# Separate buffers, another order of heads and of Wo's halves in the last attention units, and another split of the last token tile, in an eight-core cross-attention block

**Profile.** One profiled execution on the slowest core, in us unless ns is written; L12 is line 12 of the kernel. 1 busy time (PEld: TensorE's weight loads), 2 busy tenths in 40 slices (PEclk: granted clock), 3 DMA queues, 4 the chain that ended last, 5 costly groups with the idle time before them and its releaser, 6 DMA issues.

```text
span 275.9 us, 4199 instructions; the slowest of 8 cores (270.7 to 275.9 us)
## 1 busy us (share of the span) xinstructions
PE 243.7 (88%) x1378; PEld 184.2 (67%) x1378; DVE 204.4 (74%) x350; ACT 197.8 (72%) x407; POOL 147.7 (54%) x176
## 2 busy tenths in 40 slices
PE   8299998999999999999999896785999788956895
PEld 8278786797798788787887774564887634424342
DVE  0782688889899879797979876265566389997944
ACT  1263688978979778789788974487467599991560
POOL 0394407737249368469768255179433057661650
PEclk9869999999999999999999999797999999995599
DMA  6995244656518423322431009018000000000003
GB/s 146 296 286 132 76 153 125 205 170 192 189 40 305 135 97 114 115 83 90 149 104 38 0 2 362 18 38 328 19 1 0 2 0 0 0 0 2 0 0 152
DMA packets 14069, 28.73 MB, mean 104 GB/s; under 512 B 1632, under 2 KB 1760, under 8 KB 13536
## 3 DMA queue, kind: packets, MB, share of 16 engines
q1 hardware_dynamic: 14048, 28.47, 31.9%
HBM read 27.41 MB, written 1.05 MB: 103 GB/s over the span
## 4 chain that ended last, share of the span: by engine, by line
PE 57%; DVE 22%; ACT 9%; issue 4%; DMA 3%; POOL 2%; SPq 0%; ACTq 0%; DVEq 0%
PE banks L1030 12%; PE banks L1115 8%; PE banks L1074 6%; PE banks L1023 6%; PE banks L1083 6%; PE banks L1229 6%; PE banks L1097 4%; PE banks L1098 4%; DMA ct_raw<-in_ctx_t 3%; DVE conv L957 3%; DVE ptL L800 3%; DVE banks L952 3%; ACT probs L548 3%; DVE chunk_max L966 3%; PE banks L1048 2%
## 5 line engine op out<-in xcount | busy, mean ns | idle before, releaser
L445 POOL TENSOR_SCALAR probs<-probs,inv_sum 128x512 f32<-128x512 f32 x64 | 43.9, 698 | 65.1 <-DVE inv_sum L795 65.1
L548 ACT ACTIVATE probs<-banks,neg_max 128x512 f32<-128x512 f32 x64 | 43.7, 695 | 6.9 <-DVE neg_max L790 6.7
L556 ACT CAST ptH<-banks 128x512 fp32r<-128x512 f32 x64 | 34.6, 591 | 18.9 <-PE banks L1083 10.9
L800 DVE TENSOR_TENSOR ptL<-banks,ptH 128x512 fp32r<-128x512 f32 x64 | 41.0, 682 | 9.3 <-ACT ptH L556 8.7
L790 DVE TENSOR_REDUCE neg_max<-banks 128x2 f32<-128x1024 f32 x32 | 38.6, 1215 | 3.1 <-PE banks L1074 3.1
L1083 PE MATMUL banks<-consts,probs 128*128 128x128 f32 x256 | 34.1, 274 | 4.1 <-DVE ptL L800 4.1
L1083 PEld LDWEIGHTS banks<-consts,probs 128*128 128x128 f32 x256 | 29.1, 140 | 10.3 <-issue 5.6
L1097 PE MATMUL banks<-ptH,vHL 128*128 128x512 f32 x64 | 26.9, 420 | 1.5 <-DVE context L808 1.3
L488 POOL TENSOR_TENSOR conv<-conv,left_tap 128x511 f32<-128x511 f32 x15 | 19.0, 1269 | 15.7 <-DVE conv L957 15.7
L1098 PE MATMUL banks<-ptL,vHL 128*128 128x512 f32 x64 | 26.0, 406 | 0.0
L1115 PE MATMUL banks<-acts,cH 128*128 128x512 f32 x64 | 22.0, 417 | 3.1 <-DVE acts L882 3.1
(11 more groups left out here) (130 smaller groups left out, 583.2 us busy)
## 6 DMA issues: line engine op xcount, KB each, us to landing
prep<-in_w SPq DMA_DIRECT2D x48, 256.0 KB, 3.0
stage<-in_wk SPq DMA_DIRECT2D x8, 256.0 KB, 4.1
stage<-in_wq SPq DMA_DIRECT2D x8, 256.0 KB, 4.0
stage<-in_wv SPq DMA_DIRECT2D x8, 256.0 KB, 3.6
stage<-in_wo SPq DMA_DIRECT2D x8, 256.0 KB, 4.3
act_out<-in_w SPq DMA_DIRECT2D x2, 1024.0 KB, 7.2
act_q<-in_w SPq DMA_DIRECT2D x2, 1024.0 KB, 7.4
x_sb<-in_x SPq DMA_DIRECT2D x2, 512.0 KB, 6.6
```

The source lines that it names most:

```text
L445: pool.tensor_scalar(tile, tile, inv_sum[:, u % 2, q:q + 1], 1.0, ALU.mult, ALU.mult).then_inc(probs_done, 1)
L548: act.activation(probs[:, u % 2, q], scores[:, u % 2, q], ACT.Exp, bias=neg_max[:, u % 2, q:q + 1], accum_out=row_sum[:, u % 2, q:q + 1]). ...
L556: act.copy(pt_tile(ptH, u, q), turned[:, q]).then_inc(pt_high, 1)
L800: dve.tensor_tensor(pt_tile(ptL, u, q), turned[:, q], pt_tile(ptH, u, q).bitcast(F32), ALU.subtract).then_inc(pt_low, 1)
```

**Timings so far.**

| | before |
|---|---|
| time, median of 3 runs | 278.11 us (277.69 to 279.06) |
| profiled execution | 277.7 us |
| its span on the slowest core | 275.9 us (cores 270.7 to 275.9) |
| mean granted TensorE clock, slowest core | 0.949 |
| busy: PE, DVE, ACT, POOL | 243.7, 204.4, 197.8, 147.7 us |

**Reference program.**

```python
def reference(x, ctx, g_xattn, g_ffn, Wq, bq, Wk, bk, Wv, bv, Wo, w1, conv_w, conv_b, w2):
    # x, ctx: (8, 512, 512); 16 heads of 64; w1: (2048, 512); w2: (512, 2048)
    Q, K, V = layernorm(x) @ Wq.T + bq, ctx @ Wk.T + bk, ctx @ Wv.T + bv      # per head
    context = softmax(Q @ K.T / 8) @ V
    x = x + tanh(g_xattn) * (context @ Wo.T)
    h = bit_linear(layernorm(x), w1)              # rounded tokens, ternary weights
    h = silu(depthwise_conv1d(h, conv_w, conv_b)) # three taps along the sequence
    return x + tanh(g_ffn) * bit_linear(h, w2)
```

**Modification.** Four things. Exponentials of units 30 and 31 go to the buffer of weight pieces, turned values of unit 28 to parts of Wo's buffers, whose halves change places. Head 13 is weighed ahead of head 12 and in another bank, heads 14 and 15 in halves of the queries, with products of Wo between them. GpSimd writes the first four high parts of Wo; the last scores against qH come ahead of those against qL. The last token tile is centred apart from its scaling, rounded on VectorE, and two chunks' hidden values are computed for the first three tiles ahead of it.

```diff
-WAKE, WARM = 24, 20
+WAKE, WARM = 24, 10
-WO_LOWS, WO_BY_POOL = {29: (0, 1), 31: (2, 3)}, 4
+WO_LOWS, WO_BY_POOL = {29: (0, 1, 2), 31: (3,)}, 4
+WO_HIGHS_AT = 27
+EARLY, EARLY_TOKENS = 2, 3
...
-        token_acc = [banks[:, b] for b in (6, 0, 1, 2)]
+        token_acc = [banks[:, b] for b in (0, 1, 2, 6)]
...
-        woH = acts[:, 0:2].rearrange("p a c s -> p (a c) s")
-        woL = acts[:, 2:4].rearrange("p a c s -> p (a c) s")
+        woH = acts[:, 2:4].rearrange("p a c s -> p (a c) s")
+        woL = acts[:, 0:2].rearrange("p a c s -> p (a c) s")
...
+            late_probs = prep[:, 0:4].rearrange("p (a q) s -> p a q s", a=2)
...
             if kind == "O":
-                return NTASKS
+                return nth("Q", NP - 1)
...
+        def probs_tile(u, q):
+            return late_probs[:, u % 2, q] if u >= UNITS - 2 else probs[:, u % 2, q]
+        def pt_apart(pt):
+            return (woH if pt is ptH else woL)[:, 6:8].rearrange("p a (b k) -> p (a b) k", b=2)
         def pt_tile(pt, u, q):
+            if u == UNITS - 4:
+                return pt_apart(pt)[:, :, q * P:(q + 1) * P]
...
+        def weighed(h):
+            return {H - 4: H - 2, H - 3: H - 3}.get(h, h + 1)
         def head_bank(h):
-            return banks[:, 3] if h == H - 1 else head_out
+            return {H - 1: banks[:, 3], H - 3: proj}.get(h, head_out)
...
+            def split_wo_high(n):                      # GpSimd
+                i = NWO + n
+                pool.wait_ge(stage_in[i % STAGES], 16 * (i // STAGES + 1))
+                pool.wait_ge(task_done, last_reader(i))
+                pool.wait_ge(weight_high, i)
+                pool.tensor_scalar(woH[:, n], stage[:, i % STAGES], 1.0, 1.0, ALU.mult, ALU.mult).then_inc(weight_high, 1)
...
+                if u == WO_HIGHS_AT:
+                    for n in range(WO_BY_POOL):
+                        split_wo_high(n)
+                    context_low(5)
+                if u == UNITS - 3:
+                    pool.wait_ge(task_done, NTASKS)
...
+            t = TC - 1
+            pool.wait_ge(rstd2_done, TC)
+            pool.wait_ge(centred, 1)
+            pool.tensor_scalar(conv[:, CONV_BUFS - 1], xn[:, t], rstd[:, t:t + 1], 1.0, ALU.mult, ALU.mult).then_inc(deviations, 1)
...
             def exponentials(u):                       # ScalarE
-                wait(act, turned_done, 2 * u - 2)
+                if u < UNITS - 2:
+                    wait(act, turned_done, 2 * u - 2)
+                else:
+                    act.wait_ge(w1_even, W1_PIECES // 2)
...
             def turned_high(u):
-                    if u % 4 < 2 and q == 0:
+                    if u == UNITS - 4 and q == 0:
+                        act.wait_ge(task_done, nth("Q", NP - 1))
+                    elif u == UNITS - 3 and q == 0:
+                        act.wait_ge(pv_done, weighed(H - 3))
+                    elif u == UNITS - 2 and q == 0:
+                        act.wait_ge(pv_done, weighed(H - 4))
+                    elif u % 4 < 2 and q == 0:
...
-            upper_rows(11)
             exponentials(27)
             high_part("Q", NP - 1)
+            upper_rows(11)
+            turned_high(26)
             context_high(5)
-            turned_high(26)
...
-            split_wo(0)
-            split_wo(1)
             turned_high(28)
             exponentials(30)
-            upper_rows(12)
             turned_high(29)
             exponentials(31)
+            turned_high(30)
             upper_rows(13)
-            turned_high(30)
-            split_wo(2)
             turned_high(31)
-            split_wo(3)
+            upper_rows(12)
             context_high(6)
-            upper_rows(14)
             split_wo(4)
             split_wo(5)
+            upper_rows(14)
             upper_rows(15)
...
-            round_tokens(3)
...
-            add_context(12)                            # VectorE
             turned_low(29)
             inverse_sum(31)
+            turned_low(30)
             add_context(13)
-            turned_low(30)
             turned_low(31)
-            add_context(14)
+            add_context(12)
             split_wo_low(4)
             split_wo_low(5)
+            add_context(14)
             add_context(15)
...
+            def last_token_step():
+                t = TC - 1
+                steps, col = tile_chain[t % 2], slice(t, t + 1)
+                dve.tensor_scalar(xn[:, t], x_sb[:, t], mean_var[:, t, 0:1], None, ALU.subtract).then_inc(centred, 1)
+                dve.wait_ge(centred, 1)
+                steps.then(dve.tensor_reduce(up_max[:, col], xn[:, t], AX_X, ALU.max, apply_absolute_value=True))
+                wait_apart(dve, rstd2_done, TC)
+                steps.then(dve.tensor_scalar(up_max[:, col], up_max[:, col], rstd[:, col], None, ALU.mult))
+                steps.then(dve.tensor_scalar(up_step[:, col], up_max[:, col], QUANT_EPS, 1 / 127, ALU.max, ALU.mult))
+                steps.then(dve.reciprocal(up_inv[:, col], up_step[:, col]), apart=True)
+                dve.wait_ge(deviations, 1)
+                steps.then(dve.tensor_scalar(xn[:, t], conv[:, CONV_BUFS - 1], up_inv[:, col], ROUND, ALU.mult, ALU.add))
+                dve.tensor_scalar(xq[:, t], xn[:, t], ROUND, None, ALU.subtract).then_inc(last_xq_done, 1)
+                dve.tensor_scalar(up_gain[:, col], up_step[:, col], w_mean[:, 0:1], None, ALU.mult).then_inc(up_gain_done, 1)
...
+            def score_keys_first(i):                   # TensorE: as score(i), its products with qL last
...
+                pe.wait_ge(task_high, nth("Q", pair))
+                for step in ((qH, kH, 0), (qH, kL, 1)), ((qL, kH, 2),):
+                    if step[0][2] == 2:
+                        pe.wait_ge(task_low, nth("Q", pair))
...
+            def weigh_half(h, half, parts):            # as weigh, for 256 of the 512 queries
...
+            def weigh_apart(h):
+                pe.wait_ge(pt_high, 2 * UNITS - 2)
+                pe.wait_ge(pt_low, 2 * UNITS - 2)
+                pe.wait_ge(context_done, H - 2)
+                weigh_half(h, 0, (pt_apart(ptH), pt_apart(ptL)))
+                weigh_half(h, 1, (ptH[:, :, 0, 256:512], ptL[:, :, 0, 256:512])).then_inc(pv_done, 1)
+            def weigh_last(half):
+                h, units = H - 1, UNITS - 2 if half == 0 else UNITS
+                pe.wait_ge(exp_done, 2 * UNITS)
+                pe.wait_ge(pt_high, 2 * units)
+                pe.wait_ge(pt_low, 2 * units)
...
-            score(14)
+            score_keys_first(14)
             turn(27)
             project("V", NP - 1)
             score(15)
             turn(28)
+            weigh(13)
+            turn(29)
             weigh(12)
-            turn(29)
-            weigh(13)
             turn(30)
-            wo_pairs(0, (0, 1))
+            weigh_last(0)
+            wo_pairs(0, (0,))
             turn(31)
-            weigh(14)
-            weigh(15)
-            wo_pairs(0, (2, 3, 4, 5, 6))
+            weigh_apart(14)
+            wo_pairs(0, (1,))
+            weigh_last(1)
+            wo_pairs(0, (2, 3, 4, 5))
+            wo_pairs(0, (6,))
...
             turn_tokens(2)
+            pe.wait_ge(xqT_done, EARLY_TOKENS)
+            for f in range(EARLY):
+                hidden_of(f, slice(0, EARLY_TOKENS * P))
             for _ in range(WARM):
...
             for f in range(FC):
-                for c in range(DC):
-                    mm = pe.matmul(hidden(f), w1q[:, c, f * P:(f + 1) * P], xqT[:, c], start=(c == 0), stop=(c == DC - 1))
-                mm.then_inc(up_done, 1)
+                hidden_of(f, slice(EARLY_TOKENS * P if f < EARLY else 0, S)).then_inc(up_done, 1)
```

More of the change, by code:

```diff
@@ L270, in gated_cross_attention_block @@
         wo_done, x1_done, var2_done, rstd2_done = sem("wo_done"), sem("x1_done"), sem("var2_done"), sem("rstd2_done")
+        centred, deviations, last_xq_done = (sem(n) for n in ("centred", "deviations", "last_xq_done"))
         xq_done, xqT_turned, xqT_done, up_spread, up_scale_done = (sem(n) for n in ("xq_done", "xqT_turned", "xqT_done", "up_spread", "up_scale_done"))
@@ L443, in normalise @@
                 for q in range(2):
-                    tile = probs[:, u % 2, q]
+                    tile = probs_tile(u, q)
                     pool.tensor_scalar(tile, tile, inv_sum[:, u % 2, q:q + 1], 1.0, ALU.mult, ALU.mult).then_inc(probs_done, 1)
@@ L449, in context_low @@
                 pool.tensor_tensor(cL[:, p], context[:, p % 2], cH[:, p].bitcast(F32), ALU.subtract).then_inc(c_low, 1)
+            def split_wo_high(n):
[4 more added lines that the diff above has]
+                pool.tensor_scalar(woH[:, n], stage[:, i % STAGES], 1.0, 1.0, ALU.mult, ALU.mult).then_inc(weight_high, 1)
             for u in range(UNITS):
                 normalise(u)
-                if u - 1 in CONTEXT_SPLIT_AT and u < UNITS - 1:
+                if u - 1 in CONTEXT_SPLIT_AT and u < WRITTEN_OUT:
                     context_low(CONTEXT_SPLIT_AT[u - 1])
```

(111 more changed lines are left out.)

**Effect.** New time over old: 0.9666, so faster.

| | before | after |
|---|---|---|
| undisturbed executions | 277.28 to 279.06 us | 267.55 and 269.54 us |
| ratio after to before | | 0.9666 (95% interval 0.9606 to 0.9725) |
| profiled execution, its span | 277.7, 275.9 us | 269.54, 267.7 us |
| spans of the cores | 270.7 to 275.9 us | 261.4 to 267.7 us |

In three of the five executions after, the cores of one die or of both ran at a granted clock of about 0.86 and took 278 to 280 us; they are left out of the ratio, and the median of all five, 281.47 us, says nothing of the change. At 278.11 us before, the ratio is 9.3 us less.

A forecast was written before the change was run, and what follows sets the result against it. The prediction took TensorE to be held back by short exchanges with other engines from the last two head pairs to the first MLP chunk; 278.1 - 8 - 1.3 = 268.8, taken as 269.6 us because handshakes seldom tighten fully, range 266.8 to 273.0.

The forecast's parts named there:

- the attention part: Last two head pairs to the last Wo product: 6 to 7 us of TensorE idle time and 1.5 us clock loss go, 8 in all.
- unit 30's and 31's own exponential buffer: Late attention: exponentials of units 30 and 31 written without waiting for old readers; within the 8 us, no size of its own.
- Starting the last Q scores before qL: Late attention: the last Q scores start before qL; counted within the 8 us, no size of its own.
- Four high parts of Wo on GpSimd: Late attention: four of Wo's high parts prepared earlier on GpSimd; counted within the 8 us, no size of its own.
- Wo work "in the gaps": Late attention: Wo work put into TensorE's gaps; counted within the 8 us, no size of its own.
- The remaining wait ahead of head 14: Attention: heads 12 and 13 must be added before head 14 is weighed, a wait of about 2 us that stays.
- The way to the other side: TensorE stalls ahead of head 14, clock falls, some 55 Wo matmuls lose 11 us: 279.8 us; chance of slower 0.03.
- centring and rounding: Last token tile: centring overlaps the power, VectorE rounds with two short operations instead of ScalarE; about 0.8 us less.
- the early chunk: First MLP chunk: three quarters of its columns are multiplied ahead, halving its 1.05 us; 0.5 us less.
- The MLP kept its pace: From the first chunk on, VectorE sets the pace, unchanged, so the earlier gains reach the end.

**Why the prediction held, and which of its terms did not.**

The main cause of the measured 9.3 us (ratio 0.9666) is that TensorE waits less in the last attention units: that stage gives 7.0 us. The largest part of it that one edit shows is that unit 28's turned values no longer wait until head 12 is weighed. In the kernel before, ScalarE stood still for that:

```profile
168.82 1.07 ACT L556 CAST ptH<-banks 128x512 fp32r<-128x512 f32 x2 [3.17 <-PE banks L1098]
```

TensorE in turn waited for the parts that ScalarE and VectorE make of each turn, 3.7 us in three waits, and on four of the eight cores it then ran at the lower clock. The stage from the last Q projection's high part to the first residual add took 37.8 us before and 30.9 after (medians of eight cores). With unit 28's buffer and the order of heads both put back into the changed kernel it takes 34.4 us; with the order alone put back, 31.4. So the two bring 3.6 us, 3.0 of them the buffer.

A fall below is a stretch in which the granted clock is 0.50, and the medians mix cores that fell with cores that did not. On cores that did not fall the same three stages are 33.7, 31.4 and, after the change, 29.4 us: 2.3 for the buffer, which also spared half the cores a fall, and 2.0 for the order, of which a fall took 1.5 back on most cores.

Point by point:

- The forecast was 269.6 us, a ratio of 0.969; measured was 0.9666, at 278.11 us before 268.8 us, inside the range of 266.8 to 273.0. The forecast had taken a share of TensorE's idle time as a whole and put no price on any single rearrangement in attention. That the total came out says little of each of them, and two brought nothing or next to nothing.
- The forecast took 8 us from the attention part: 6 to 7 of idle time, 1.5 of clock. The stage gave 7.0 us in the median of the cores, and 7.75 between the cores with the longest span. By clock: before, every core fell at least once (four once, four twice, one of these for longer). After, seven fell once and one did not. Without a fall the stage takes 29.4 us after; before, 36.9 less one fall of 1.5 gives an estimate of 35.4. Idle time thus brought about 6 us, the clock about 1.
- Counting unit 30's and 31's own exponential buffer among the gains was wrong: with it put back alone the stage stays at 30.8 us. The step that failed is taking a wait in the code for one that ends last. ScalarE's cast ahead of it had already waited for the same turn.
- Starting the last Q scores before qL brought next to nothing. They start 0.79 us after qH instead of 1.61. But the turn of unit 27 behind them then waits 0.7 us for unit 26's rest, since VectorE now adds head 11 between qL and that rest. The V projection, two steps on, starts 4.05 us after qH on core 5 before (160.53 against 156.48) and 4.10 on core 0 after (161.34 against 157.24).
- Four high parts of Wo on GpSimd: put back on ScalarE, 0.4 us where the clock holds.
- Wo work "in the gaps" was right in size but its cause was not named. What removed the 3.1 us wait for Wo's halves was mostly a cut of one group: pairs 2 to 5 no longer wait for pair 6, whose rest VectorE makes after adding head 15. With the group whole again the stage takes 32.7 us, 1.8 more.
- The remaining wait ahead of head 14, forecast at about 2 us, is 2.3, for the reason given: VectorE adds heads 13 and 12 late. These lines of the chain after (start us, us, what) show it.

```profile
175.83 1.29 DVE ptL L842 x2
177.12 0.66 DVE context L850
177.78 0.14 issue
177.91 3.56 PE banks L1169 x16
```

- The way to the other side (TensorE stalls ahead of head 14, and 55 matmuls of Wo at the lower clock cost 11 us) was half right. About the end of that wait or within 2 us behind it the clock does fall on seven of eight cores, and 16 half-width products take 3.56 us where eight at full clock took 0.95. But it comes back about as these 16 end and costs 1.5 us, not 11.
- The last token tile: 0.8 us from centring and rounding and 0.5 from the early chunk were forecast, 1.3 in all. Measured was 1.6 (8.12 to 6.52 us), 1.06 up to the turn of the last tile and 0.54 from there to the first scaled chunk; with all of this put back and attention left as changed, 8.12 us return. The mechanism is as forecast but for its last step. VectorE centres and takes the maximum while GpSimd takes the power; the timeline after reads

```profile
209.13 0.49 DVE L997 TENSOR_SCALAR xn<-conv,up_inv 128x512 f32<-128x512 f32 x1
209.65 0.43 DVE L998 TENSOR_SCALAR xq<-xn 128x512 bf16<-128x512 f32 x1
...
210.13 0.40 PE L1292 MATMUL banks<-ident,xq 128*128 128x128 bf16 x4
...
210.57 0.59 ACT L719 COPY xqT<-banks 128x512 bf16<-128x512 bf16 x1 [2.42 <-PE banks L1292]
211.05 0.59 ACT L733 COPY up_scale<-banks 128x512 f32<-128x512 f32 x1
...
211.74 1.30 DVE L1012 TENSOR_TENSOR banks<-banks,up_scale 128x512 f32<-128x512 f32 x2 [1.54 <-ACT up_scale L733]
```

  Two VectorE operations of 0.49 and 0.43 us stand for ScalarE's 0.82 and 0.64. What releases the first chunk is now the copy of the scales, and no longer the product.

- The MLP kept its pace (49.9 us before, 49.4 after), so the gains reached the end.

Buffer and order (3.6 us) and the cut group (1.8) were each put back into the changed kernel; they make 5.4 of the stage's 7.0 in the medians. On cores that did not fall they make 4.3 and 1.8, 6.1 in all, beside the estimate of 6.0 for the stage without falls. So the 1.6 us that the medians leave over are for the most part clock and not a further rearrangement; the halves of heads 14 and 15 were not tested apart.

**What to carry to other kernels.**

When a chain of engines hands units on, look for the buffer whose reader comes last: one separate buffer for the unit ahead of the long reader was worth 2.3 us at full clock and 3.0 with the falls it removed, the largest single part of the reordering. A new buffer behind an operation of the same engine that already waited for the same event buys nothing. And a group of products that waits once for its slowest input is to be cut where that input is made last.

**What the runs showed of the hardware.**

The losses of clock come in whole steps, and a stage's time with it. Eight cores that do the same work in the changed kernel took 29.4 us (one core, no fall) or 30.7 to 30.9 us (seven, one fall each). With Wo's pairs 2 to 6 waited for as one group again the times were 31.2, about 32.7 and 34.2 us, for a clock over the same 40 us of 1.00, 0.96 and 0.91.

Which core falls is not settled by the program alone. In the changed kernel all eight cores have the same wait of 2.3 us ahead of head 14, and seven fell about its end or within 2 us behind it. In the kernel that differs only in the last token tile, the attention part is the same, and three of eight fell there. With the old order of heads there are waits of 0.8 and 1.6 us in its place, and no core fell. That the shorter waits are the reason is likely, but no run here varies them alone.

A weighing matmul of 512 columns took 0.23 us at full clock and 0.43 after a fall, near a factor of two. The Trainium skill, "TensorE: Matmul & The Clock Gate", section "What's actually happening", names two states of the clock, 1.2 and 2.4 GHz. The trace of the changed kernel agrees: in the 6 us with a mean of 0.84 the granted clock is 1.00 up to 178.1 us and 0.50 from 178.2 on. Two cores of the kernel with the old last token tile do not fit it: from 180 to 238 us their granted clock was 0.81, and their 512-column products of Wo started 0.26 us apart.
